# A selective scan in a two-layer tower: the weighing of a unit is put behind the first scan of the next unit

### What is the reference?

```python
def _mamba(x, in_w, conv_w, conv_b, xproj_w, dt_w, dt_b, A_log, D, out_w):
    ...
    dA = jnp.exp(dt[..., None] * A)
    dBu = dt[..., None] * Bm[:, :, None, :] * u[..., None]

    def step(h, ins):
        dA_t, dBu_t, C_t = ins
        h = dA_t * h + dBu_t
        y = jnp.einsum('bdn,bn->bd', h, C_t)
        return (h, y)
    ...
    y = jnp.swapaxes(ys, 0, 1) + u * D
    y = y * jax.nn.silu(z)
    return jnp.einsum('bld,ed->ble', y, out_w)
```

### What was edited?

VectorE's order in the scan loop is changed, and no operation is added or removed. Before, a unit is scan, scan, weigh. Now the weighing of a unit stands between the two scans of the next one, and the last unit of all is weighed behind the loop. `take_y` stands behind the second scan of the second unit of the next pair, instead of behind the first scan of its first unit. VectorE's `side` (adding outputs, `finish_dt`, the sum for `lin_w`) runs one unit later. The other engines' programs are as before.

```diff
                     if not opens_pass(c):
                         dve.wait_ge(carried, carries_before(c, i) + 1)
                     scan(c, i, 0)
-                    if i == 0 and c > 0:
+                    before = divmod(unit(c, i) - 1, UNITS)
+                    if unit(c, i) > 0:
+                        weigh(*before)
+                    scan(c, i, 1)
+                    if i == 1 and c > 0:
                         take_y(c - 1, 1)
-                    if i == NST:
+                    if i == NST + 1:
                         take_y(c, 0)
-                    scan(c, i, 1)
-                    weigh(c, i)
-                    side(c, i)
+                    if i > 0:
+                        side(*before)
+            weigh(NCH - 1, UNITS - 1)
```

### What does the profiler show before the change?

The page is one execution under the profiler, slowest core; times in us unless marked ns, Lnnn a source line. Parts: engine busy times, 40 slices in busy tenths (PEclk is TensorE's granted clock), DMA queues, the critical chain, the costliest instruction groups (busy, mean ns, idle before and its releaser), DMA issues.

```text
span 1360.0 us, 13430 instructions
## 1 busy us (share of the span) xinstructions
PE 1084.5 (80%) x4550; PEld 715.5 (53%) x4550; DVE 1099.7 (81%) x1225; ACT 634.9 (47%) x1027; POOL 692.2 (51%) x326
## 2 busy tenths in 40 slices
PE   6775796798679778967986897699775658999998
PEld 5433454564465455546654654564464446565654
DVE  1534989999998999999989999998999996535231
ACT  3134656545545564565566355555653332232332
POOL 3204566765766575666657656756666643202000
PEclk9975796799689779957987897789576659999999
DMA  7003434344444444344444334444457320000000
GB/s 216 1 0 103 139 114 150 127 141 132 134 137 140 141 137 141 128 139 140 141 135 141 128 127 142 135 142 132 140 184 232 134 68 1 0 0 1 0 31 31
DMA packets 85488, 149.74 MB, mean 110 GB/s; under 512 B 11729, under 2 KB 17575, under 8 KB 85001
## 3 DMA queue, kind: packets, MB, share of 16 engines
q1 hardware_dynamic: 85036, 148.36, 33.7%
q10 hardware_dynamic: 384, 0.52, 0.1%
HBM read 146.23 MB, written 2.62 MB: 109 GB/s over the span
## 4 chain that ended last, share of the span: by engine, by line
DVE 40%; PE 37%; issue 17%; ACT 3%; SPq 2%; POOL 1%; DMA 1%; DVEq 0%; POOLq 0%; ACTq 0%
DVE psum L1211 33%; PE psum L536 14%; PE psum L599 6%; PE psum L858 4%; DVE state L1218 3%; PE psum L784 2%; PE psum L577 2%; PE psum L760 2%; PE psum L833 2%; PE psum L747 2%; PE psum L544 1%; DVE dt L1197 1%; DVE norm L1169 1%; DMA out_w<-in_b_out_w 1%; POOL state L456 1%
## 5 line engine op out<-in xcount | busy, mean ns | idle before, releaser
L456 POOL TENSOR_TENSOR state<-dtu,b_bc 128x1024 f32<-128x1024 f32 x256 | 600.6, 2354 | 351.8 <-PE psum L599 339.3
L599 PE MATMUL psum<-ident,state 128*128 128x128 f32 x2048 | 346.5, 327 | 200.1 <-DVE state L1218 200.1
L599 PEld LDWEIGHTS psum<-ident,state 128*128 128x128 f32 x2048 | 290.8, 169 | 312.0 <-DVE state L1218 253.4
L955 ACT ACTIVATE psum<-dt,a_neg 128x512 f32<-128x512 f32 x512 | 332.9, 682 | 242.9 <-DVE state L1218 238.5
L1218 DVE TENSOR_TENSOR state<-psum,c_bc 128x1024 f32<-128x1024 f32 x256 | 313.6, 1225 | 8.8
L1211 DVE TENSOR_TENSOR_SCAN psum<-psum,carry,state 128x512 f32<-128x512 f32 x256 | 315.5, 1275 | 0.2 <-ACT psum L955 0.2
L1211 DVE TENSOR_TENSOR_SCAN psum<-psum,state 128x512 f32<-128x512 f32 x256 | 299.8, 1214 | 10.3 <-ACT psum L955 5.5
L536 PE MATMUL psum<-normT,fold_w 128*128 128x512 f32 x512 | 236.7, 608 | 5.2 <-ACT u L901 3.5
L536 PEld LDWEIGHTS psum<-normT,fold_w 128*128 128x128 f32 x512 | 95.2, 195 | 105.3 <-issue 101.5
L951 ACT COPY carry<-psum 128x2 f32<-128x2 f32 x128 | 20.3, 159 | 187.3 <-DVE state L1218 186.9
L447 POOL TENSOR_TENSOR dtu<-dt,u 128x1024 f32<-128x1024 f32 x16 | 37.7, 2354 | 73.4 <-DVE dt L1197 73.4
(11 more groups left out here) (117 smaller groups left out, 980.7 us busy)
## 6 DMA issues: line engine op xcount, KB each, us to landing
b_bc<-bc_scratch SPq DMA_DIRECT2D x256, 256.0 KB, 3.5
c_bc<-bc_scratch SPq DMA_DIRECT2D x256, 256.0 KB, 3.2
w<-in_w SPq DMA_DIRECT2D x2, 1024.0 KB, 7.1
out<-resid SPq DMA_DIRECT2D x8, 256.0 KB, 2.1
conv_bc<-in_f_conv_w SPq DMA_DIRECT2D x1, 1024.0 KB, 9.1
conv_bc<-in_b_conv_w SPq DMA_DIRECT2D x1, 1024.0 KB, 12.1
proj_w<-in_proj_w SPq DMA_DIRECT2D x1, 635.2 KB
ids<-in_ids SPq DMA_DIRECT2D x1, 512.0 KB
```

The lines of the kernel that those rows point to most:

```text
L456: pool.tensor_tensor(state[:, r, :, :], dtu_s[slot_of(c)][:, 2 * pair:2 * pair + 2, :], b_bc[:, r, :].unsqueeze(1).to_broadcast([P, 2, CHU ...
L599: mm = pe.matmul(y_block(t, m2), state[:, n % RING, m2, t * P:(t + 1) * P], ident[:, :], is_transpose=True, start=False, stop=(i % NST == ...
L955: act.activation(banks[:, m2, :], dt_s[slot_of(c)][:, m, :], ACT.Exp, scale=a_neg[:, d, q, m:m + 1]).then_inc(decay_ready, 1)
```

### How long did it take before?

| | |
|---|---|
| Median of 3 runs | 1361.27 us (1360.82 to 1361.78) |
| Profiled execution, its span | 1361.91 us, 1360.0 us |
| TensorE matmul, busy | 1084.5 us (80%) |
| VectorE, busy | 1099.7 us (81%) |
| ScalarE, busy | 634.9 us (47%) |
| GpSimd, busy | 692.2 us (51%) |
| Chain that ended last | VectorE 40%, TensorE 37%, issue 17%, ScalarE 3% |
| Mean granted clock of TensorE | 0.84 |

### What did the forecast say?

The prediction took VectorE to set the pace, its operations back to back over units of two scans and a weighing. It summed 1361 - 31 - 20 + 34 + 7 + 6 = 1357 us, range 1342 to 1375 us.

### Did it help?

Change in run time: +2.3%.

| | before | after |
|---|---|---|
| Median | 1361.05 us | 1392.57 us (1392.44 to 1393.64, 4 runs) |
| Ratio | | 1.0233 (95% interval 1.0216 to 1.0251) |
| Profiled span | 1360.0 us | 1390.6 us |
| VectorE waits for decays (L1211, ScalarE) | 5.7 us, 3 times | 96.0 us, 51 times |
| VectorE waits before taking y (L1226, TensorE) | 27.4 us, 13 times | none |

The change made the kernel slower by 31.5 us. Units are counted from 0 here, as `i` in the code.

The account below looks back on a forecast made before the run.

Parts of the forecast that it names:

- 31 us from the order of the operations: VectorE's scan loop: an independent scan ahead of each weighing saves about 0.12 us per unit, 256 x 0.12 = 31 us.
- 20 us from VectorE's wait before it takes y: Before taking y: the reduction gets some 3.4 us more, so about 20 of 27.5 us of waiting go.
- 7 us at seven chunk ends, about 1 us each, for ScalarE's first copies of the gated y: Chunk ends: first gated copy comes 6.1 us after taking y starts; y one unit later costs about 1 us each, 7 us.
- 34 us at the Silus and their table loads, as 24 places of 1.4 us: Silu pairs: decays there after 5.8 us, wanted after 4.5 us; 1.3 to 1.7 us stall each, 24 x 1.4 = 34 us.
- 6 us at softplus, as 14 places of 0.4 us: At softplus: a cost of 14 x 0.4 = 6 us.
- The way to the slower side: Longer stalls: y handed over later, TensorE behind, GpSimd's ring slots late, another 2 us per chunk, about 1373 us; slower had chance 0.37.

### Why was the prediction wrong?

**The main cause.** The change makes the kernel slower because VectorE now waits for ScalarE's decays for 96.0 us in place of 5.7 us. A unit, counted from 0, is two scans and a weighing on VectorE; the decays are the factors of the scans, which ScalarE writes into the PSUM banks. ScalarE may write the decays of a unit when the unit two before it is weighed. With the weighing moved behind the next unit's first scan, only one scan (1.1 us) lies between that weighing and the scan that wants the decays, in place of two scans and a weighing (3.4 us). Other work of ScalarE that stands ahead of the decays in its program, with its own waits for TensorE, then holds VectorE up.

With the weighing late and y taken early the kernel took 1379.58 us; with y taken late and the weighing where it was, it took 1345.46 us, beside 1362.41 us for the kernel before. So the late weighing alone costs 17.2 us and the late y alone saves 17.0 us; together they cost 31.5 us, since both use the same slack. The late y adds 10.0 us of waits for decays in the old order and 38.3 us with the weighing late. Two edits to ScalarE's program alone show that this is the path: moving two gated copies behind the next decays took 24.2 us off the kernel after, and leaving out the Silus and their table loads took 36.7 us off, 5.9 us of it ahead of the scans.

**The forecast** was 1357 us, in the range 1342 to 1375 us. Its sum named most of the effects that came, but two sizes that mattered were far too small, one effect was left out, and the step that failed most took the two moves as one delay. From the first weighing to the last one the kernel after takes 1018.0 us (127.6 to 1145.6 us) and the kernel before 988.2 us. The 29.8 us between them are, in the terms of the forecast, -34 (order) - 27.4 (y) + 26.8 (gated copies) + 49.8 (Silus) + 5.5 (softplus) + 8.3 (copy of `low`) + 0.9 (GpSimd).

- *31 us from the order of the operations.* Right: a unit takes 3.37 us in place of 3.51 us. The 29.8 us between first and last weighing hold 90.3 us of new waits for ScalarE, 0.9 us for GpSimd, and 27.4 us less before y, which leaves 34 us saved by the order.
- *20 us from VectorE's wait before it takes y.* Too small: all 27.4 us of it went.
- *7 us at seven chunk ends, about 1 us each, for ScalarE's first copies of the gated y.* This was the step that failed most: 26.8 us. The copy comes 6.1 us after the taking of y starts, as forecast (648.28 to 654.37 us), and the decays of unit 3 are used 8.05 us after it. In the kernel before the scan that wants them started 10.6 us after the taking of y (624.69 to 635.26 us); in the kernel after VectorE is free for it 4.5 us after (651.66 us, a scan of 1.22 us, less the overlap of 0.10 us, gives 652.78 us). The late y takes a unit, 3.5 us, from this span, and the new order another 2.6 us: it puts one scan more ahead of the taking of y and one weighing behind the scan. The forecast took both moves as one delay of about 1 us and didn't work out when VectorE wants the decays. About 1 us is the stall of the late y in the old order, where 8.05 - 7.1 = 1.0 us is left; 0.8 to 1.9 us was measured there, 8.6 us in all. With these copies put behind the decays the kernel after took 1368.34 us, 24.2 us less.
- *34 us at the Silus and their table loads, as 24 places of 1.4 us.* Too small: 49.8 us at 30 places. The forecast counted some 30 places and let about 8 hide at units 17 and 21, which would leave 22 and not 24. Units 17 and 21 have 14 such places; none hid altogether, and they stood for 14.4 us. The other 16 stood for 41.1 us, 5.7 us of it in the kernel before too, which is 2.2 us of new stall at each. The 1.4 us came from a ScalarE that doesn't wait between Silus. At one chunk end of the kernel after it waits 0.72 us for the projection at 638.83 us, so that the decays start 6.0 us after the last ones in place of 5.13 us at the same place of the kernel before, and the scan stood for 2.16 us. At the seven chunk ends of the kernel before this distance was 5.1 to 6.2 us, so the row that the forecast used was the shortest of them; in the kernel after it was 5.6 to 7.0 us. With Identity in place of Silu and without the loads the kernel after lost 36.7 us and the kernel before 5.3 us, of which 5.9 and 4.9 us lie ahead of the first weighing. Each load shows as 1.28 us, and the operation behind it starts 0.02 us later at 640.74 us. The Trainium skill ("ScalarE: Activation LUTs", What ACT_TABLE_LOAD costs) has the same 1283 ns for the load and another 1380 ns of drain behind it for each switch; this trace agrees with the first and doesn't show the second.
- *6 us at softplus, as 14 places of 0.4 us.* The sum is right at 5.5 us, and partly by luck: only 7 places stood, for 0.5 to 1.0 us each.
- *Not in the sum:* 8.3 us at unit 20, where ScalarE waits for TensorE's projection and copies its result, `low`, before it writes the decays. With y taken early this stall was gone.

The way to the slower side was named as GpSimd's ring slots coming late. Half of that came: TensorE was later, and ScalarE waited 46.0 us for it before the gated copies in place of 13.3 us. But GpSimd's slots added only 0.9 us. The delay reached VectorE by ScalarE's order, as the decays stood in its program behind the copy.

### What carries over to other kernels?

Moving one operation later on the engine that sets the pace shortens the time that every engine behind it has to hand its buffers back. List for each of them the longest stretch of side work, its own waits for a third engine included, and set it against the time from the release to the next use in the new order; here a scan wanted its decays 3.4 us after the release before the change and 1.0 us after it, and they take 0.7 to 0.9 us. Two moves can use up the same slack, also where one of them gains by itself: so reckon the span from the release to the use with both in, and look first for a wait for a third engine that stands ahead of work that is urgent.

### What did the runs show of the hardware?

In the kernel before, the weighing waits for the scan just ahead of it and starts 0.03 us behind its end (630.60 beside 630.57 us); the next scan has no such wait and starts 0.09 us before the weighing ends (631.74 beside 631.83 us). In the kernel after, the weighing at 646.03 us starts 0.09 us before the scan ahead of it ends. Putting an independent scan between took a unit from 3.51 to 3.37 us, or 0.14 us for one such wait, and about 34 us over 256 units. The Trainium skill ("VectorE: DVE Perf Modes", The DRAIN you can't avoid) reports for eight tensor copies in a row that a semaphore after each took the same time as one after the last. In this kernel the wait for the operation just ahead does cost, and the measured 0.14 us decides.
